# GpSimd's scatter transfers in the attention batches: eight in a row, or four, two and two around two small powers

### What does this kernel compute?

```python
x = x + attn_b(layernorm(x))      # out = qk v, normalised by mean and variance, times u, @ Wout.T
x = x + ffn(layernorm(x))         # top-2 router, experts
# in attn_b:
mu = jnp.mean(out, axis=-1, keepdims=True)
var = jnp.var(out, axis=-1, keepdims=True)
out = (out - mu) * jax.lax.rsqrt(var + EPS) * ln_w + ln_b
out = u * out
return out @ Wout.T + bout
```

### What does the change do?

The eight transfers are no longer issued by one call. Tiles 0 and 1 (four transfers) come first, after the same two waits; then the router's power; then tile 2 (two transfers); then the output's power; then tile 3 (two transfers). In body 7 the router's power stays behind the output's, and behind tile 3. What each instruction computes or moves is the same.

```diff
             def b_body(b, parity, has1, has3, has4, routes, routed):
                 if routed:
-                    scatter(b - 2, 1, parity)
+                    pool.wait_ge(r_idx, B + b - 1)
+                    pool.wait_ge(r_cols, B + b - 1)
+                    scatter_tile(b - 2, parity, 0)
+                    scatter_tile(b - 2, parity, 1)
                 if routes and has1:
                     route_inv_std(b - 1, 1)
+                if routed:
+                    scatter_tile(b - 2, parity, 2)
                 out_inv_std(b)
+                if routed:
+                    scatter_tile(b - 2, parity, 3)
                 if not has1:
                     route_inv_std(b - 1, 1)
                 if has4:
```

### What does the profiler show before the change?

How to read it: one execution, slowest core, us unless ns; L and a number is a source line. 1 busy time by engine, 2 the same in 40 slices (tenths; PEclk the granted TensorE clock), 3 DMA queues, 4 the chain that set the end, 5 groups by cost and what they waited for, 6 DMA issues and landing times.

```text
span 737.8 us, 14403 instructions
## 1 busy us (share of the span) xinstructions
PE 589.3 (80%) x3728; PEld 526.5 (71%) x3729; DVE 490.9 (67%) x1707; ACT 254.2 (34%) x536; POOL 388.2 (53%) x399
## 2 busy tenths in 40 slices
PE   2799888887978588779999899998975889769740
PEld 2677777776967588768889777787865789668640
DVE  4899889786576657755776766756656647436545
ACT  2544323331344344542341322223130245335420
POOL 3123677766777777740324361524325177777760
PEclk9899999997799889999999999989998789979985
DMA  9420122132656477600313413101201266658869
GB/s 313 144 93 23 66 72 73 64 118 95 196 170 208 151 224 216 231 19 1 58 30 79 66 59 57 59 12 48 98 20 59 75 188 181 202 167 256 269 220 341
DMA packets 65271, 92.60 MB, mean 126 GB/s; under 512 B 9894, under 2 KB 49713, under 8 KB 65206
## 3 DMA queue, kind: packets, MB, share of 16 engines
q1 hardware_dynamic: 41688, 41.68, 19.2%
q0 software_dynamic: 18592, 40.18, 17.3%
q10 hardware_dynamic: 4928, 9.97, 4.5%
HBM read 47.35 MB, written 48.62 MB: 130 GB/s over the span
## 4 chain that ended last, share of the span: by engine, by line
PE 39%; issue 14%; DVE 13%; POOL 13%; DMA 10%; SPq 3%; ACT 3%; POOLq 0%; DVEq 0%; ACTq 0%
POOL slots L972 7%; DMA chosen<-work,DEST 6%; PE ps L409 5%; PE ps L648 5%; PE ps L430 4%; POOL chosen L1021 4%; PE ps L265 3%; PE ps L266 3%; PE ps L267 3%; DVE work L1145 2%; DMA work<-slots 2%; PE ps L422 2%; SPq L338 2%; PE ps L508 2%; DMA work<-chosen 2%
## 5 line engine op out<-in xcount | busy, mean ns | idle before, releaser
L972 POOL DMA_INDIRECT slots<-XNR,IDX x128 | 140.9, 1101 | 117.1 <-DVE IDX L1234 81.7
L1021 POOL DMA_INDIRECT chosen<-work,DEST x160 | 169.2, 1057 | 53.2 <-issue 39.1
L809 ACT ACTIVATE work<-ps,GW 128x256 f32<-128x256 f32 x160 | 67.3, 472 | 115.0 <-PE ps L511 67.0
L495 PE MATMUL ps<-con,work 128*128 128x128 f32 x320 | 55.4, 304 | 37.3 <-DMA work<-slots 20.7
L495 PEld LDWEIGHTS ps<-con,work 128*128 128x128 f32 x320 | 40.8, 156 | 42.3 <-issue 28.2
L409 PE MATMUL ps<-wout_s,work 128*128 128x256 f32 x256 | 64.8, 403 | 0.0
L1392 DVE TENSOR_TENSOR IND<-BESIDE,EC 128x2 f32<-128x2 f32 x80 | 12.6, 157 | 65.2 <-DMA chosen<-work,DEST 64.6
L508 PE MATMUL ps<-we_h,XH 128*128 x160 | 52.2, 326 | 3.8 <-DVE XL L1404 3.8
L409 PEld LDWEIGHTS ps<-wout_s,work 128*128 128x128 f32 x256 | 49.9, 205 | 6.9
L508 PE MATMUL ps<-we_h,win_h 128*128 x160 | 51.0, 319 | 4.5 <-ACT work L809 3.3
L881 ACT ACTIVATE work<-ps 128x256 f32<-128x256 f32 x32 | 12.3, 384 | 108.6 <-PE ps L616 56.6
(11 more groups left out here) (181 smaller groups left out, 1616.6 us busy)
## 6 DMA issues: line engine op xcount, KB each, us to landing
work<-slots SPq DMA_DIRECT2D x160, 130.0 KB
work<-chosen ACTq DMA_DIRECT2D x8, 1024.0 KB, 6.8
slots<-PAD SPq DMA_DIRECT2D x32, 130.0 KB
X<-chosen POOLq DMA_DIRECT2D x8, 512.0 KB, 6.0
out<-X SPq DMA_DIRECT2D x8, 512.0 KB, 4.8
work<-chosen SPq DMA_DIRECT2D x4, 1024.0 KB, 8.7
X<-x SPq DMA_DIRECT2D x1, 3072.0 KB, 18.8
chosen<-work,DEST POOLq DMA_INDIRECT x160
```

The costliest lines, as they stand in the source:

```text
L495: last = pe.transpose(ET4[j][:, at:at + P], XR[:, 2 * j + v, c * P:(c + 1) * P], ident)
L809: act.mul(YO[:, s, :], GB[j % 2][:, v * D:(v + 1) * D], GW[:, s:s + 1]).then_inc(e_y, 1)
L972: pool.indirect_dma_start(out=slots[half], out_offset=bass.IndirectOffsetOnAxis(ap=IDX[parity][:, j:j + 1], axis=0), in_=XNR[parity][:, t, ...
L1021: pool.indirect_dma_start(out=chosen[half], out_offset=bass.IndirectOffsetOnAxis(ap=DEST[:, s:s + 1], axis=0), in_=YO[:, s, :], in_offset= ...
```

### How fast was the old version?

| | |
|---|---|
| time, median of 3 runs | 741.18 us (739.45 to 742.78) |
| the profiled execution: time, span | 739.65 us, 737.8 us |
| mean granted TensorE clock | 0.913 |
| busy: TensorE, VectorE, ScalarE, GpSimd | 80%, 67%, 34%, 53% |
| chain that ended last: TensorE, VectorE, GpSimd, DMA | 39%, 13%, 13%, 10% |
| scatter transfers (L972) on that chain | 7% of the span |
| scatter transfers, all | 128, 1101 ns each |

### What was expected?

GpSimd's queue was taken to bound the attention stage by delaying the output's normalisation. Five batches at 2.4 us (12 us) and 0.8 us in the last gave 741.2 - 12.8 = 728.4 us, range 725.0 to 733.5.

### Faster or slower?

Change in run time: -1.0%.

The changed kernel takes 735.27 us (median of 6, 732.57 to 736.83), beside 740.83 us for the kernel before. The ratio on record is 0.9896 with a 95% interval of [0.9861, 0.993]; the quotient of the two medians, 0.9925, lies in it too. So it is faster, by about 1% (5.6 us between the medians, 7.7 us by the ratio). The direction was forecast, the size was not: 728.4 us was predicted, and 12.8 us of gain. The profiled execution after took 736.83 us (span 734.9), the slowest of its six; the one before took 739.65 (span 737.8). So the two traces differ by only 2.9 us.

What follows compares the result with a forecast made beforehand.

Steps and rivals of the forecast that it cites:

- What bounds the stage: Attention stage: GpSimd's queue decides when the output can be normalised; two transfers behind the output's power bring it 2.53 us earlier.
- The size of the advance: GpSimd's queue: the output's power follows the sixth transfer, not the eighth (ends 434.79 and 437.32), so comes 2.53 us earlier.
- The path behind the normalisation: After the output's normalisation: VectorE without a pause up to the gating at 445.65, then ScalarE and TensorE.
- That 2.4 us of each batch would come off the time: Attention batches 2 to 6: 2.4 us put to each of five batches, 12 us.
- The price of the rival: TensorE's granted clock: five batches at 34.80 instead of 31.48 us lose 16.6 us, ending near 745; slower by over 0.5%: 0.03.
- That the last batch would give 0.8 us: Last attention batch: the output's power goes first anyway and waits for the moments, so only 0.8 us of gain.
- The rest of the span: Outside the attention batches counted: no gain or loss entered the sum, 741.2 - 12.8 = 728.4 us.

### Why was the prediction right in its direction and wrong in its size?

The main cause of the gain: the output's power leaves GpSimd 2.3 us earlier in each of the five attention batches whose loop bodies issue eight transfers and then both powers (batches 2 to 6). The main cause of the shortfall: TensorE's granted clock, which the sum left as it was. It fell to half behind the router's logits six times and not four in batches 1 to 6 of the two traces, and in the last batch it was at half while the logits ran. With filler products that keep TensorE busy ahead of the logits in both versions, the change moves the time from 742.39 to 727.36 us, by 15.0; without them it moves it from 740.83 to 735.27, by 5.6. In the traces with fillers batches 2 to 6 take 163.01 and 148.21 us; the clock still fell three times there in the version before and once in the changed one, and with 1.65 us for each of the two falls between them, 11.5 of the 14.8 us are the change itself, close to the 12 forecast for these batches. The mean granted clock over all runs, and not only the traced ones, points the same way: without fillers 0.906 before and 0.901 with the change (13 and 10 runs of one session), with them 0.916 and 0.9175 (10 and 4 runs).

- **What bounds the stage: right.** The prediction said that the two last transfers ahead of the output's power stand on the chain, and it counted nothing for the place of the router's power. With only those two transfers moved the kernel took 736.40 us, as with the whole change within the noise (735.27 and 736.03 us in other sessions); with only the router's power moved ahead it took 744.63 us, with no gain over 742.21 us for the kernel before in the same session.
- **The size of the advance: right but for a tenth.** Two transfers of 2.53 us were counted, of which 2.4 were to arrive. The output's power comes 10.91 us after the batch's first transfer and not 13.22, which is 2.31; with only the two transfers moved it comes after 10.71 us, 2.51 earlier. At full clock throughout, batches took 31.48 and 31.60 us before, and 29.22 and 28.97 us in two kernels that issue the output's power behind the sixth transfer (one with the whole change in these batches, one with the two transfers alone): 2.3 to 2.6 less.
- **The path behind the normalisation: misread for the kernel before, without cost.** The prediction let the chain run on VectorE from the normalisation up to the gating. Before, it left VectorE with the normalisation and ran through TensorE's query products; in the changed kernel it runs through the gating, as said. Both take 9.10 us from the normalisation to the logits (440.23 to 449.33 and 439.75 to 448.85), so the advance arrives there whole. The chain in batch 3, before and after:

```profile
442.19 1.09 PE ps L639 x8
...
449.33 1.95 PE ps L430 x16
```

```profile
445.26 1.22 DVE work L1532 x2
...
448.85 1.95 PE ps L430 x16
```

- **That 2.4 us of each batch would come off the time: this step failed.** The sum took five times 2.4 us as gained, put a change of the clock at nothing, and kept the half clock only as a rival that would need all five batches. The clock fell in single batches, behind the logits. One such fall costs about 1.65 us: before, batches took 31.48 us without one, 33.15 with one and 34.80 with two in a row; with the change 29.22 without one, 30.85 with one and 32.74 with two. In the traces, batches 1 to 6 have four falls before (batch 4 has two) and six after, one in each. So the two batches that had run at full clock shrank from 31.5 us to 30.85 and 30.66, by 0.6 to 0.9 us; those that had been hit before kept the whole 2.3 or more. Batches 2 to 6 together gained 10.2 us of the 12 forecast, with one fall more. A further fall ahead of them, in batch 1, cost 1.7 (from that batch's output power to the first transfer of batch 2 it took 19.30 us before and 20.99 after). That one is luck: the change does not touch batch 1, and a second trace of the changed kernel has none there. How many falls a trace holds varies in any case: without fillers it is four to six in batches 2 to 6 in four traces with the output's power behind the sixth transfer, and four and seven in two traces with it behind the eighth.
- **The price of the rival: wrong.** The prediction set a batch of 34.80 us against one of 31.48 and added five such losses, to end near 745 us. The batch whose four products took 0.97 us took 33.15 us, with a fall just behind them, and the one of 34.80 had two. The base held four falls already, so two in each of the five batches would add six, about 10 us, and end near 738.
- **That the last batch would give 0.8 us: wrong in sign.** There the output's normalisation does start earlier after the first transfer (10.46 us and not 11.46). But the router's power now stands behind the last two transfers too, and ends after 14.33 us and not 12.70. The router's normalisation on VectorE waits for it, and TensorE's transposes and logits wait for that. VectorE's and then TensorE's timeline of the changed kernel, last batch, and TensorE's before:

```profile
564.95 1.38 DVE L1193 TENSOR_SCALAR XNR<-X,rmv,rrstd 128x256 f32<-128x256 f32 x4 [2.00 <-POOL rrstd L956]
566.25 1.28 DVE L1532 TENSOR_TENSOR work<-work 128x512 f32<-128x512 f32 x2
```

```profile
566.38 1.97 PE L422 MATMUL ps<-con,XNR 128*128 128x128 f32 x8 [1.77 <-DVE XNR L1193]
...
569.04 3.58 PE L430 MATMUL ps<-par,XT 128*128 128x8 f32 x16 [0.69 <-ACT XT L723]
```

```profile
576.04 1.95 PE L430 MATMUL ps<-par,XT 128*128 128x8 f32 x16 [0.69 <-ACT XT L723]
```

  The logits start 18.46 us after the batch's first transfer, before 17.71, and 17.91 with the old order put back in this batch alone: the order costs 0.55 to 0.75 us. The gating is not where it is lost, as it ends after 16.95 and 16.91 us. From this batch's first transfer to the experts' first scatter it took 29.77 us before and 32.72 after, and 32.29 with the old order put back. Most of the loss is the clock (0.83 in that stretch before, 0.79 after): the logits took 3.58 us and not 1.95, and the first four output products 1.91 and not 1.21. This needs neither the new order nor the advance: with only the router's power moved, this batch runs as before the change, and its logits took 3.58 us and the whole 32.28. What sets where the low stretch lies was not found.
- **The rest of the span was taken as unmoved.** From the experts' first scatter to the end the traces show 149.70 us before and 151.60 after, with the clock at 0.84 and 0.82. In the four traces without fillers that have six transfers ahead of the output's power it is 151.1 to 151.8, in the two with eight 149.1 and 149.7; with fillers it is 150.2 with the change and 150.6 before. So it may not be chance alone, but no run isolates its cause.

The two traces lie 2.9 us apart and so miss 9.9 of the 12.8 us: 1.8 in batches 2 to 6 (one fall more), 2.45 ahead of them (1.7 the fall in batch 1, 0.8 before any changed instruction runs), 3.75 in the last batch (0.8 counted as gained, about 0.7 of order, about 2.3 of half clock) and 1.9 behind it, which stay open. The medians miss 7.2 us; how these divide was not measured. Why the clock falls in one batch and not in another is not settled either. In batch 2 TensorE was busy for 1.97 us between 416 and 419 us with the change and for 1.49 us before, with the logits in the same place, and yet it was with the change that the clock fell just behind.

### What carries over to other kernels?

When an in-order queue issues slow transfers ahead of a short operation that others wait for, put the short operation as early as its input allows, and move only the transfers that stand between the two: here two of eight carried everything. Then look at every power that moves with them, the last pass of the loop above all, where the order may differ. And before a shorter wait is counted as time, look at the granted clock behind it: a gain of 2.3 us was worth 0.65 wherever a fall of the clock came new, and work given to TensorE in its waits gave the rest back in the changed kernel, though it gave nothing to the kernel before.

### What did the runs show of the hardware that was not expected?

More work on TensorE made the kernel faster: with five filler products of 512 columns and three of 256 in each body the changed kernel took 727.36 us, without them 735.27 and 736.03 in other sessions. In its trace one fall of the clock is left in batches 1 to 6, where there were six. On the kernel before the same fillers gave nothing (742.39 us beside 742.21), and three of four falls stayed. The Trainium skill, "TensorE: Matmul & The Clock Gate", Part 1, says that the throttled state is the default and that activity releases it. The filled kernels agree in direction, with the clock at 1.00 in four of the change's five bodies; the higher busy time ahead of a fall in the unfilled one shows that busy time alone did not tell which body is hit.

In batches 2 to 4 the first half of the router's power on GpSimd took 0.80 us where it had taken 0.26, in the place where it now meets VectorE's product of two tiles in SBUF (L1488, in batch 3 from 433.84 us, beside GpSimd's 433.81 to 434.61). In batches 5 and 6 the product meets the second half instead, and that took 1.34 us where it had taken 1.04. The 0.5 us are more than the 0.22 by which the advance fell short; other steps of the queue became shorter (the output's power, 1.04 for 1.16). With six transfers ahead of it the same operation met no such product and took 0.26 us. The Trainium skill, "GPSIMD Engine Reference", section 1 (Specifications), says that GpSimd shares its SBUF interfaces with VectorE, with contention from instructions that have two SBUF inputs, and these rows agree.
